# The experts' up and gate products, contracted as 128 + 64 rows instead of 96 + 96

### Which function is being tuned?

```python
D, E, TOP_K, H = 192, 8, 2, 512
cap = ceil(1.25 * TOP_K * N / E)                  # N = 576 tokens: 180
logits = xf @ gate_w.T                            # top 2 of 8, softmax over them
buf = zeros((E * cap + 1, D)).at[safe].set(x_rep) # rows put in their experts' slots
z = rmsnorm(2 * buf[e]) * norm_w[e]               # (cap, 192)
gu = einsum('ecd,ehd->ech', z, w13)               # 1024 columns: gate and up
g, u = split(gu, 2)
y = buf + einsum('ech,edh->ecd', silu(g) * u, w2)
out = weighted sum of each token's two rows of y
```

### What does the change do?

The 192 features are cut 128 + 64. The weights' first tile holds rows 0 to 127, and their second holds rows 128 to 191 twice, one copy above the other. The second operand of z holds the high part of its 64 rows in its upper half and the low rest of the same rows in the lower half, so one matmul of 128 rows does both products with the high weights. A group takes five matmuls. The repeated 64 features are also stored and gathered (rows of 256 elements in the scratch tensor, not 192), and w13 is laid out with 128 rows a half, not 96.

```diff
+DT = D - 128
+XW = 128 + 2 * DT
-        x_scr = nc.dram_tensor("x_scratch", (T + 1, D), F32).ap()
+        x_scr = nc.dram_tensor("x_scratch", (T + 1, XW), F32).ap()
-            w13p.append(ar[0:HF, o:o + EW13].bitcast(F16).rearrange("p (x j n) -> p x j n", x=2, j=2))
+            w13p.append(ar[:, o:o + EW13].bitcast(F16).rearrange("p (x j n) -> p x j n", x=2, j=2))
-        zp2 = [carve(at, 2, 2, CAP, rows=HF, dt=F16) for _ in range(2)]
+        zp2 = [carve(at, 3, CAP, dt=F16) for _ in range(2)]
-        zr = carve(at, E - 1, 2 * D, rows=SH)
+        zr = carve(at, E - 1, 2 * XW, rows=SH)
...
-                sp.dma_start(x_scr[128 * i:128 * i + r, :], xs[0:r, i, :]).then_inc(x_stored, 16)
+                sp.dma_start(x_scr[128 * i:128 * i + r, 0:D], xs[0:r, i, :]).then_inc(x_stored, 16)
+                sp.dma_start(x_scr[128 * i:128 * i + r, D:], xs[0:r, i, 128:D]).then_inc(x_stored, 16)
...
-                        ins = tr(bk[0:HF, CAP * j + SH * k:CAP * j + SH * k + SH],
-                                 zr[:, e - 1, D * k + HF * j:D * k + HF * j + HF], idf[0:SH, 0:SH])
+                        ins = tr(bk[:, CAP * j + SH * k:CAP * j + SH * k + SH],
+                                 zr[:, e - 1, XW * k + 128 * j:XW * k + 128 * j + 128], idf[0:SH, 0:SH])
...
-                for j in range(2):
+                for out0, out1, c0, o in ((0, 128, 0, 0), (0, DT, 128, CAP), (DT, 128, 128, CAP)):
                     for x in range(2):
-                        if x == 1 and j == 0:
+                        if x == 1 and o == 0:
                             pe.wait_ge(xs_done, NT)
                         for i in range(NT):
                             r = rows_of(i)
-                            ins = mm(bk[0:HF, CAP * j:CAP * j + CAP], xsp[0:r, x, i, HF * j:HF * j + HF],
+                            ins = mm(bk[out0:out1, o:o + CAP], xsp[0:r, x, i, c0:c0 + out1 - out0],
                                      oh[0:r, 0, i, :], start=i == 0 and x == 0, stop=i == NT - 1 and x == 1)
...
-                            n = 0
-                            for wx, zx in ((0, 0), (0, 1), (1, 0)):
-                                for j in range(2):
-                                    ins = mm(bk[:, CAP * m:CAP * m + CAP], w13p[e][:, wx, j, f:f + 128], zp2[e % 2][:, zx, j, :],
-                                             start=n == 0, stop=n == 5)
-                                    n += 1
+                            w, z = w13p[e], zp2[e % 2]
+                            for n, (rows, wx, j, zx) in enumerate(((128, 0, 0, 0), (128, 0, 0, 1), (128, 1, 0, 0),
+                                                                   (128, 0, 1, 2), (DT, 1, 1, 2))):
+                                ins = mm(bk[:, CAP * m:CAP * m + CAP], w[0:rows, wx, j, f:f + 128], z[0:rows, zx, :],
+                                         start=n == 0, stop=n == 4)
...
-                for j in range(2):
-                    ins = v.scalar_tensor_tensor(out=zp2[e % 2][:, 1, j, :], in0=bk[0:HF, CAP * j:CAP * j + CAP], scalar=nw[:, j, e:e + 1],
-                                                 in1=zp2[e % 2][:, 0, j, :], op0=ALU.mult, op1=ALU.subtract)
+                zp = zp2[e % 2]
+                st_.do(v.scalar_tensor_tensor(out=zp[:, 1, :], in0=bk[:, 0:CAP], scalar=nw[:, 0, e:e + 1],
+                                              in1=zp[:, 0, :], op0=ALU.mult, op1=ALU.subtract))
+                ins = v.scalar_tensor_tensor(out=zp[DT:, 2, :], in0=bk[DT:, CAP:2 * CAP], scalar=nw[DT:, 1, e:e + 1],
+                                             in1=zp[DT:, 2, :], op0=ALU.mult, op1=ALU.subtract)
...
-                    nc.gpsimd.indirect_dma_start(zr[:, e - 1, D * k:D * k + D], None, x_scr[:, :],
+                    nc.gpsimd.indirect_dma_start(zr[:, e - 1, XW * k:XW * k + XW], None, x_scr[:, :],
...
-        "w13": c(x["L1_ffn_w13"].transpose(2, 0, 1).reshape(2, HF, E, 2 * FH).transpose(1, 2, 0, 3)),
+        "w13": folded(x["L1_ffn_w13"].transpose(2, 0, 1)),
```

More of the change, by code:

```diff
@@ L185, in tower @@
         cols = sb("cols", [HF, 10])
-        nw = sb("nw", [HF, 2, E])
+        nw = sb("nw", [128, 2, E])
         idf, idh = sb("idf", [128, 128]), sb("idh", [128, 128], F16)
@@ L192, in tower @@
         spare, tid = sb("spare", [128, 1]), sb("tid", [128, NT])
-        zero = sb("zero", [128, D])
+        zero = sb("zero", [128, XW])
         slot = sb("slot", [SH, 2])
@@ L487, in _ @@
             sp.dma_start(x_scr[T:, :], zero[0:1, :]).then_inc(cleared, 16)
-            sp.dma_start(y_scr[SLOTS:, :], zero[:, :]).then_inc(cleared, 16)
+            sp.dma_start(y_scr[SLOTS:, :], zero[:, 0:D]).then_inc(cleared, 16)
             for i in range(NT):
@@ L1362, in z_low @@
                     st_.do(v.tensor_tensor(cws[:, n, :], cwx[:, n, :, 0], cwx[:, n, :, 1], ALU.add))
-                for j in range(2):
-                    ins = v.scalar_tensor_tensor(out=zp2[e % 2][:, 1, j, :], in0=bk[0:HF, CAP * j:CAP * j + CAP], scalar=nw[:, j, e:e + 1],
-                                                 in1=zp2[e % 2][:, 0, j, :], op0=ALU.mult, op1=ALU.subtract)
-                    if j == 0:
-                        st_.do(ins)
+                zp = zp2[e % 2]
[3 more added lines that the diff above has]
+                                             in1=zp[DT:, 2, :], op0=ALU.mult, op1=ALU.subtract)
                 frees(ins, "z", e)
@@ L1713, in z_high @@
                     st_.do(a(cwx[:, LATE.index(e)], bk[0:SH, 2 * CAP:2 * CAP + 4].rearrange("p (s x) -> p s x", s=2), ACT.Copy))
-                st_.do(a(zp2[e % 2][:, 0, 0, :], bk[0:HF, 0:CAP], ACT.Copy, scale=nw[:, 0, e:e + 1]))
-                a(zp2[e % 2][:, 0, 1, :], bk[0:HF, CAP:2 * CAP], ACT.Copy, scale=nw[:, 1, e:e + 1]).then_inc(z_hi, 1)
+                st_.do(a(zp2[e % 2][:, 0, :], bk[:, 0:CAP], ACT.Copy, scale=nw[:, 0, e:e + 1]))
+                a(zp2[e % 2][:, 2, :], bk[:, CAP:2 * CAP], ACT.Copy, scale=nw[:, 1, e:e + 1]).then_inc(z_hi, 1)
             def positions(e):
@@ L1863, in _ @@
             pool.wait_ge(cleared, 32)
-            pool.wait_ge(x_stored, 16 * NT)
+            pool.wait_ge(x_stored, 32 * NT)
             wait_evac(pool, "tok")
@@ L1891, in tiles, with folded @@
         return c(a.reshape(a.shape[0] // p, p, *a.shape[1:]).swapaxes(0, 1))
+    def folded(a):
+        return c(np.stack([a[0:128], np.concatenate([a[128:], a[128:]])], axis=2))
     patches = x["x"].reshape(B, 3, 6, 16, 6, 16).transpose(1, 3, 5, 0, 2, 4).reshape(CPP, T)
@@ L1916, in laid_out @@
         "gateT": tiles(x["L1_ffn_gate_w"].T, HF),
-        "nw": tiles(x["L1_ffn_norm_w"].T, HF),
-        "w13": c(x["L1_ffn_w13"].transpose(2, 0, 1).reshape(2, HF, E, 2 * FH).transpose(1, 2, 0, 3)),
+        "nw": folded(x["L1_ffn_norm_w"].T[:, None]).reshape(128, 2, E),
+        "w13": folded(x["L1_ffn_w13"].transpose(2, 0, 1)),
         "w2": c(x["L1_ffn_w2"].transpose(2, 0, 1).reshape(4, 128, E, D).transpose(1, 2, 0, 3)),
```

### Where does the old version spend its time?

How to read it: one execution, slowest core, us unless ns; L and a number is a source line. 1 busy time by engine, 2 the same in 40 slices (tenths; PEclk the granted TensorE clock), 3 DMA queues, 4 the chain that set the end, 5 groups by cost and what they waited for, 6 DMA issues and landing times.

```text
span 281.6 us, 6379 instructions
## 1 busy us (share of the span) xinstructions
PE 239.2 (85%) x2433; PEld 186.9 (66%) x2433; DVE 197.7 (70%) x553; ACT 152.9 (54%) x294; POOL 108.2 (38%) x137
## 2 busy tenths in 40 slices
PE   1956996994777987979889999989999999997694
PEld 1722574784677973534676959756588998996483
DVE  1777999478997578699588695697816783454265
ACT  4539666445688572785796684845114774440100
POOL 9030592011224955653900033041078664037200
PEclk9985899799597799999999979999979999999569
DMA  7997462233200199800070039702019997012102
GB/s 214 331 242 153 112 253 62 66 70 71 90 3 2 17 203 206 167 1 1 2 84 2 0 30 125 103 0 63 2 39 136 167 156 126 22 47 65 35 0 63
DMA packets 21233, 24.87 MB, mean 88 GB/s; under 512 B 11165, under 2 KB 16802, under 8 KB 20980
## 3 DMA queue, kind: packets, MB, share of 16 engines
q0 software_dynamic: 4992, 11.29, 25.5%
q1 hardware_dynamic: 16212, 13.19, 16.9%
HBM read 30.47 MB, written 3.44 MB: 120 GB/s over the span
## 4 chain that ended last, share of the span: by engine, by line
PE 46%; DVE 25%; ACT 8%; issue 7%; another core or an unknown queue 4%; POOL 1%; DVEq 0%; ACTq 0%
PE bank L877 10%; PE bank L630 7%; PE bank L889 5%; DVE arena_k L1009 3%; PE bank L545 3%; PE bank L602 2%; PE bank L720 2%; PE bank L575 2%; PE bank L590 2%; PE bank L697 2%; PE bank L738 2%; PE bank L902 2%; DVE st L940 2%; DVE arena L1016 2%
## 5 line engine op out<-in xcount | busy, mean ns | idle before, releaser
L630 PE MATMUL bank<-tri,idh 128*128 128x512 f16 x154 | 42.1, 398 | 0.0
L1377 DVE TENSOR_TENSOR arena<-bank,arena 128x360 f32<-128x360 f32 x16 | 8.3, 532 | 22.3 <-PE bank L877 10.3
L1730 ACT ACTIVATE arena<-bank 128x360 f32<-128x360 f32 x16 | 7.3, 467 | 28.0 <-remote 13.6
L630 PEld LDWEIGHTS bank<-tri,idh 128*128 128x128 f16 x154 | 14.8, 102 | 11.5 <-issue 2.5
L1803 POOL TENSOR_TENSOR arena<-arena,ri 128x432 f32<-128x432 f32 x8 | 7.5, 941 | 38.5 <-DVE ri L1058 38.5
L1868 POOL DMA_INDIRECT arena<-x_scratch,arena x14 | 14.7, 1049 | 17.6 <-DVE arena L1418 13.7
L1779 POOL TENSOR_TENSOR rs<-arg,mhalf 128x1 f32<-128x1 f32 (+1 forms) x20 | 11.8, 593 | 22.1 <-DVE arg L944 20.7
L561 PE MATMUL bank<-arena,arena_k 96*128 96x288 f16 (+2 forms) x144 | 19.1, 294 | 0.0
L877 PE MATMUL bank<-arena,arena_k 96*128 96x180 f16 x192 | 16.6, 240 | 1.7 <-issue 1.6
L561 PEld LDWEIGHTS bank<-arena,arena_k 96*128 96x128 f16 x144 | 14.2, 101 | 4.0
L590 PE MATMUL bank<-arena_k,arena 128*64 128x72 f16 x288 | 11.6, 212 | 6.2 <-DVE arena L1016 6.2
(11 more groups left out here) (290 smaller groups left out, 636.7 us busy)
## 6 DMA issues: line engine op xcount, KB each, us to landing
arena_k<-in_w POOLq DMA_DIRECT2D x8, 384.0 KB
arena_v<-in_w POOLq DMA_DIRECT2D x8, 384.0 KB, 7.8
arena_v<-in_xT SPq DMA_DIRECT2D x6, 288.0 KB, 3.8
arena_v<-in_wqkv SPq DMA_DIRECT2D x3, 576.0 KB, 11.2
arena_v<-v_scratch SPq DMA_DIRECT2D x32, 54.0 KB
v_scratch<-arena SPq DMA_DIRECT2D x4, 384.0 KB, 2.4
arena_k<-in_w POOLq DMA_DIRECT2D x8, 192.0 KB
arena_v<-in_w POOLq DMA_DIRECT2D x8, 192.0 KB, 8.8
```

Source lines behind the costliest of these rows:

```text
L630: mm(bank[IDLE][:, :], idh[:, :], tri[:, 0:1].broadcast_to([128, 512]), start=True, stop=True)
```

### How long did it take before?

| | before |
|---|---|
| time, median of 3 runs | 281.74 us |
| the profiled execution's own time | 283.47 us |
| its span | 281.6 us |
| mean granted TensorE clock | 0.921 |
| TensorE matmul busy | 239.2 us (85%), 2433 matmuls |
| VectorE busy | 197.7 us (70%) |
| ScalarE busy | 152.9 us (54%) |
| GpSimd busy | 108.2 us (38%) |
| read from HBM / written | 30.47 MB / 3.44 MB |
| packets of GpSimd's DMA queue | 4992, 11.29 MB |

### Faster or slower?

The edit cost 1.8% of the run time.

The changed kernel is slower. Its median is 288.08 us (286.15 to 290.07, 10 runs), against 282.85 us for the kernel before in 10 runs taken beside it. The ratio is 1.0178, with a 95% interval of 1.013 to 1.0225. The prediction was 278.5 us, between 276.4 and 281.0. The profiled executions lie closer together than the medians: spans of 281.6 us before and 284.6 us after. Some executions of a kernel are slower than its others at a lower granted clock: the ratios here leave them out, while a median is that of all runs.

A forecast was written before the change was run, and what follows sets the result against it. TensorE was taken to set the end in the expert loop. A gain of 5.0 us, less 0.3, 0.2 and 1.5 for the queue, with some of it hidden, made 3.2 us: 278.5 us, between 276.4 and 281.0.

The forecast's parts named there:

- the price of the new matmuls: Up and gate pass in the expert loop: each remaining matmul 78.5 ns, saving 0.63 us an expert, 5.0 us for eight.
- Expert 0: First expert's pass, near its first gathers' landing: counted as 0.3 us of gain, not 0.63.
- ten more selecting matmuls: Expert 0, ahead of the token matmuls: they lie beside VectorE's one-hots and cost 0 to 0.3 us.
- The landing time of 3.9 to 5.1 us: Expert 0's first gather pair: lands that long behind its issue, close to the warming matmuls' end at 211.07 us.
- The queue of weights and gathers: GpSimd's DMA queue: a third more bytes makes TensorE wait for rows of experts 4 and 5, a 1.5 us loss.
- The way to the slow side: From expert 3 on the queue, not TensorE, sets the pace: 283 us; chance of any slower result 0.08.

### Why was the prediction wrong?

**The step that failed was the price of the new matmuls.** The prediction took 78.5 ns, measured on 96-row matmuls, for each of the 40 that remain, a saving of 0.63 us an expert. Among matmuls of 128 rows that held. The fifth contracts 64 rows between matmuls of 128, and both it and the next one start late: 0.173 and 0.180 us behind their predecessors, not 0.078. The prediction put this change of size at nothing, without a row for it. That is 0.196 us for each 64-row matmul, (4.68 - 3.11) / 8. An expert's pass takes 4.68 us where it took 3.77, a loss of 0.91 us in place of the gain of 0.63.

This is the main cause of the slowdown, and it is shown from both sides. With the fifth matmul read over 128 rows and nothing else changed, the pass took 3.11 us and the kernel 282.51 us, level with the kernel before (ratio 0.9989), where the changed one took 288.08 us. With one matmul of six cut to 64 rows in the kernel before, the pass took 5.32 us, not 3.77, and the kernel 301.48 us. With the two 64-row matmuls of a bank put side by side, the pass took 3.94 us, half of the loss back. The wider rows and the third more weight bytes did not cause the slowdown: the kernel that was level with the one before had them too. It was level and not faster because the 4.0 us that it saved in the passes of experts 1 to 6 went elsewhere, about 0.5 us to a later start of expert 1's pass, 2.1 to a wait for rows and 1.7 to a lower clock behind that wait.
The trace of the kernel before had the hint. There the tokens' last chunk is 64 rows, and its weight loads stand apart from those of 128 rows (weight loads by shape, 196 to 204 us):

```profile
L828 PEld LDWEIGHTS bank<-arena 128*96 128x96 f16 x16 | 1.3, 122 | 1.0 <-issue 0.6 <-DVE arena L1327 0.2
L828 PEld LDWEIGHTS bank<-arena 64*96 64x96 f16 x4 | 0.5, 116 | 0.5
```

**How the loss reached the end.** In the two profiled executions expert 1's pass starts at 213.00 and 213.06 us. Expert 7's starts at 253.96 and 259.60 us, 5.6 us later: six passes of 0.91 us and six sets of transposes of 0.15, less 0.8 that only the kernel before had, nearly all of it at 236 us, where ten matmuls of two columns took 1.4 us and not 0.65, 0.5 of it idle. Two things gave some back. From the start of expert 7's pass to the last down product it took 13.6 us before and 12.6 after; while the output gathers were issued, TensorE had gaps in both. The last down product and the clearing of the banks took 4.8 us at a granted clock of 0.53 before and 3.1 us at 0.85 after. That leaves the 3.0 us between the spans. The medians are 5.2 us apart; where the other executions lose the rest isn't seen, since only one of each was profiled.

**Expert 0** was counted as 0.3 us of gain, with 0 to 0.3 us for ten more selecting matmuls. It gained nothing: expert 1's pass started at 213.06 us, where it was 213.00. In the changed kernel the last 25 of the 30 selecting matmuls take 3.16 us on the chain, five of them with 64 rows among larger ones, and the token matmuls start at 202.73 us, not 202.22. The landing time of 3.9 to 5.1 us that the prediction used for the first gathers was measured on expert 7's two alone, the last in the queue.

**The transposes** were not in the sum. With 128 output rows, not 96, they held TensorE 0.46 us an expert in place of 0.31. But with no 64-row matmul ahead of them they took 0.31 us again, with 128 output rows as well, so this too is the price of the change of size.

**The queue of weights and gathers** was counted as a loss of 1.5 us, with waits at the rows of experts 4 and 5. In the changed kernel no wait of TensorE for rows shows. With the fifth matmul at 128 rows and the pass at 3.11 us such a wait did appear: 2.1 us, but for expert 3's rows, whose gather took 8.8 us to land. The granted clock was 0.60 in the 4 us behind it, and the matmuls there took some 1.7 us longer for it, which the prediction's 1.5 us did not count. Issuing those rows ahead of the weights brought the kernel to 280.01 us (ratio 0.9854). So the mechanism was right for a faster TensorE, and the expert was not. The prediction's terms leave 3.0 us of gain; the 3.2 rests on a part of them being hidden, for which it gives no row.

**The way to the slow side** that the prediction named, a queue that sets the pace at 283 us, is not what happened: the kernel is slower with no wait of TensorE for a DMA from 200 to 275 us. That the time came out beyond those 283 us says nothing for it.

### What carries over to other kernels?

Count a stream of matmuls by the sizes that alternate in it, not by their number: a matmul of 64 rows among larger ones cost as much as three and a half ordinary ones here (0.27 us against 0.078). If an operand leaves rows idle, fill them with something harmless, or put small matmuls next to each other: in pairs they cost half as much in changes. Before a price is taken from the profile, look in it for the very shape that the change adds, in the weight loads kept apart by shape: their idle time shows what the mean duration of a matmul (0.24 us in every kernel here) hides.

### What did the runs show of the hardware?

- At the full granted clock matmuls of 180 columns follow each other every 0.077 to 0.079 us whether they contract 96 or 128 rows. Going to 64 rows delays that matmul by 0.095 us, and coming back delays the next one by 0.10 us.
- A matmul's own duration hardly shows it: 241 ns in the median in both kernels, and 248 for those of 64 rows. The distance of the starts does, and the idle time ahead of the weight loads.
- While GpSimd issued its ten indirect gathers of the experts' outputs, one every 1.25 us, TensorE had gaps of up to 1.1 us that wait for nothing shown, and 40 matmuls took 11.2 us. With the gathers 8 to 9 us later they took 3.26 us, and the 99 matmuls then beside the gathers had no such gap.
- The place in the queue told in the landing of an indirect gather: with the fifth matmul over 128 rows, those of experts 3 and 4, with weights in the same queue and a DMA share of 1.03 to 1.06, took 8.8 to 10.5 us, and expert 7's, the last, 5.0 and 5.6 us. Expert 7's took 3.9 and 5.1 us in the kernel before, for whose other gathers the profile gives no landing.
